# Sparse product's items rounded on ScalarE and subtracted on VectorE, its sixteen count scatters moved to the random-feature stage

### Which function is being tuned?

```python
# layer 1, the sparse product
W = jnp.zeros((1024, 1024)).at[dst_or_src_row, col].add(edge_weight)
x = x + xn @ W.T + bias + linear_attention(xn, Wq, Wk, Wv, Wo, bo)
x = x + int8_product(layernorm(x), rhs)
# layer 2
xn = layernorm(x)
h = xn @ W1.T + b
deg = 1 + count of edges per row
out = segment_sum(deg_inv_sqrt[row] * deg_inv_sqrt[col] * h[col], row)   # as a product with a matrix of edge counts
q, k, v = (xn @ Wq + bq), (xn @ Wk + bk), (xn @ Wv + bv)
q_prime, k_prime = ((elu(t @ random_matrix) + 1) / 16 for t in (q, k))
kv = einsum('bhsm,bhsd->bhmd', k_prime, v)
attention = einsum('bhsm,bhmd->bhsd', q_prime, kv) / normalizer
x = x + out + attention @ Wo + bo
x = x + top_2_of_8_experts(layernorm(x))
```

### What does the change do?

In the sparse stage GpSimd only completes the pairs of items and signals each; ScalarE rounds them and VectorE subtracts. VectorE splits items 2 and 3 ahead of the first eviction, and then two items behind each second eviction. The stage has no count scatters any more. The sixteen that it had go to the fa stage, which has two instead of one behind each of its first sixteen pieces. The numbers of scatters in the two stages between are the same as before.

```diff
                         for n in items:
                             pool.wait_ge(parts_in[n % 2], 16 * (n // 2) * len(parts))
+                            pool.sem_inc(completed, 1)
...
                         for n in range(0, count, 2):
                             for m in (n, n + 1):
-                                if n:
-                                    if m == n:
-                                        complete((n, n + 1), item_parts)
-                                    halve(m, m + 1, m - 1)
+                                if n and m == n:
+                                    complete((n, n + 1), item_parts)
                                 beside(pool, m)
...
+                        def round_items():
+
+                            for n in range(2, count):
+                                act.wait_ge(completed, n - 1)
+                                act.wait_ge(used, n + 1)
+                                act.copy(wh[:, n % SLOTS, :], raw[:, n % 2, :]).then_inc(cast, 1)
...
+                        if item_parts:
+                            round_items()
...
-                    if split_here:
+                    if item_parts:
+                        split_item(2)
+                        split_item(3)
+                        for n in range(count):
+                            evict(n // 4, n % 4)
+                            if n % 2 and n + 3 < count:
+                                split_item(n + 3)
+                                split_item(n + 4)
+                    elif split_here:
...
-        COUNT_SHARES = {"sparse": [2] * 8, "ffn8": [16] + [1] * 8, "vh": [3] * 16, "fa": [1] * 72}
+        COUNT_SHARES = {"sparse": [0] * 8, "ffn8": [16] + [1] * 8, "vh": [3] * 16, "fa": [2] * 16 + [1] * 56}
```

More of the change, by code:

```diff
@@ L959, in product @@
             cast, pool_cast = sem(name + "_item_cast"), sem(name + "_item_rounded")
+            completed = sem(name + "_items_completed")
             parts_in = [sem(f"{name}_item_parts{s}") for s in range(2)]
```

### Where does the old version spend its time?

The page is one execution under the profiler, slowest core; times in us unless marked ns, Lnnn a source line. Parts: engine busy times, 40 slices in busy tenths (PEclk is TensorE's granted clock), DMA queues, the critical chain, the costliest instruction groups (busy, mean ns, idle before and its releaser), DMA issues. The chain is left out here.

```text
span 2696.4 us, 32643 instructions
## 1 busy us (share of the span) xinstructions
PE 2215.2 (82%) x12525; PEld 1954.7 (72%) x12525; DVE 1082.4 (40%) x1465; ACT 539.3 (20%) x883; POOL 1288.6 (48%) x748
## 2 busy tenths in 40 slices
PE   5799979789476355599999999997598985699997
PEld 4799968579475344599976666664498985689897
DVE  5676738631213884511124545554612104111111
ACT  1322213320100101200023333433201012122221
POOL 2377778442353436656648888888123200111121
PEclk7899989889787577699999999998799975799999
DMA  7455556596652011243137777777522138487963
GB/s 275 156 114 117 107 151 155 55 145 97 123 93 48 1 39 32 62 125 71 32 119 229 237 235 239 231 231 232 182 106 83 70 110 351 149 280 259 323 209 55
DMA packets 250348, 399.68 MB, mean 148 GB/s; under 512 B 145511, under 2 KB 169854, under 8 KB 243330
## 3 DMA queue, kind: packets, MB, share of 16 engines
q1 hardware_dynamic: 69458, 251.84, 26.6%
q0 software_dynamic: 148512, 58.56, 14.7%
q10 hardware_dynamic: 32272, 87.87, 11.2%
HBM read 247.96 MB, written 149.54 MB: 147 GB/s over the span
## 5 line engine op out<-in xcount | busy, mean ns | idle before, releaser
L76 PE MATMUL ps<-rh,wh 128*128 128x418 f32 x1344 | 503.9, 375 | 131.5 <-DVE rl L1163 72.0
L77 PE MATMUL ps<-rl,wh 128*128 128x418 f32 x1344 | 481.6, 358 | 0.0
L78 PE MATMUL ps<-rh,wl 128*128 128x418 f32 x1344 | 480.8, 358 | 0.0
L210 POOL DMA_INDIRECT w_flat<-edge_weights x160 | 330.6, 2066 | 224.0 <-DMA w_flat<-edge_weights 138.9
L218 POOL DMA_INDIRECT cnt_flat<-edge_counts x160 | 326.2, 2039 | 228.9 <-DMA cnt_flat<-edge_counts 190.9
L76 PEld LDWEIGHTS ps<-rh,wh 128*128 128x128 f32 x1344 | 259.2, 193 | 186.9 <-issue 121.1
L76 PE MATMUL ps<-wh,rh 128*128 128x256 f32 x1280 | 365.6, 286 | 32.2 <-POOL rl L556 20.8
L77 PE MATMUL ps<-wl,rh 128*128 128x256 f32 x1280 | 364.1, 284 | 0.0
L78 PE MATMUL ps<-wh,rl 128*128 128x256 f32 x1280 | 364.0, 284 | 0.0
L76 PEld LDWEIGHTS ps<-wh,rh 128*128 128x128 f32 x1280 | 245.3, 192 | 33.8 <-issue 21.1
L77 PEld LDWEIGHTS ps<-rl,wh 128*128 128x128 f32 x1344 | 260.8, 194 | 7.0 <-issue 3.4
(11 more groups left out here) (314 smaller groups left out, 3621.7 us busy)
## 6 DMA issues: line engine op xcount, KB each, us to landing
raw<-moe SPq DMA_DIRECT2D x64, 512.0 KB, 5.2
moe_hi<-wh SPq DMA_DIRECT2D x64, 512.0 KB, 2.6
moe_lo<-wl SPq DMA_DIRECT2D x64, 512.0 KB, 4.1
expert_high<-moe_hi SPq DMA_DIRECT2D x16, 1376.0 KB, 16.0
expert_low<-moe_lo SPq DMA_DIRECT2D x16, 1376.0 KB, 20.3
w_flat<-wl POOLq DMA_DIRECT2D x4, 4096.0 KB, 38.9
raw<-w_flat POOLq DMA_DIRECT2D x24, 512.0 KB, 5.6
expert_high<-moe_hi SPq DMA_DIRECT2D x8, 1536.0 KB, 25.2
```

Of the source, the lines that this page charges most:

```text
L76: pe.matmul(out, lh, rh, start=first, stop=False)
L77: pe.matmul(out, lh, rl, start=False, stop=False)
L78: return pe.matmul(out, ll, rh, start=False, stop=last)
L210: pool.indirect_dma_start(out=w_flat[c][:, :], out_offset=bass.IndirectOffsetOnAxis(ap=self.w_index[:, t:t + 1], axis=0), in_=self.weight[ ...
```

### What were the times without the change?

| | |
|---|---|
| median of 3 runs | 2695.22 us (2693.1 to 2708.86) |
| profiled execution | 2698.24 us, its span 2696.4 us |
| TensorE, GpSimd, VectorE, ScalarE busy | 82%, 48%, 40%, 20% |
| 760 to 800 us (sparse): TensorE, GpSimd, VectorE, ScalarE busy | 29.09, 20.35, 5.98, 0.00 us of 40 |
| 1450 to 1500 us (fa): the same | 47.15, 44.48, 21.96, 19.99 us of 50 |
| 1600 to 1700 us (fa): the same | 97.06, 82.66, 52.54, 37.90 us of 100 |
| ScalarE rounding a row of 128 x 1254 in sparse | 4 in 4.65 us |
| first matmul of sparse, start of its last eviction | 707.68 us, 855.60 us |

### What happened to the run time?

Change in run time: +1.6%.

The changed kernel takes 2742.76 us (2739.79 to 2744.73) against 2696.4 us before on the same chip: 46.4 us more by the medians (1.7%). The ratios in this document, here 1.0158 with a 95% interval of 1.0131 to 1.0185, are worked out over all fast runs and so are not the quotient of the two medians. Its profiled span is 2742.1 us, against 2696.4.

A forecast was written before the change was run, and what follows sets the result against it. GpSimd was taken to set the pace in sparse and to have almost no slack in fa: 2695 - 33 + 62 = 2724 us, 2697 to 2750 in 8 of 10 cases; slower by over 1% 0.54.

The forecast's parts named there:

- Sparse: Sparse stage: GpSimd's loop sets the pace at 39.9 us a pair; 19 us leave it, last matmul about 33 us earlier.
- The round that stays: Sparse stage: plain load about 5 us, adding loads 20.9, rounding and subtractions about 3.5; together 29.5 against TensorE's 27.
- A full GpSimd: fa stage: GpSimd waits 49.2 us for matmuls, 38.2 of it once at the start, leaving 11 us of slack.
- each costs 5.1 us: fa stage: each second scatter waits 5.9 us for the first's landing, saves 0.8 us of later waiting; sixteen cost 82 us.
- The stage's end: fa stage: GpSimd ends 71 us later, 1964 us; with TensorE's tail ending about 1902 us before, fa grows by 62 us.
- The other side: fa stage: if both scatters of a piece land quickly, in 3.6 us, sixteen cost 45 us, stage grows 25, kernel 2687 us.

### Why was the prediction right, and which terms were too small?

The main cause: in the random-feature stage GpSimd's instruction stream is full, and each of the sixteen added scatters makes it stand until the scatter just issued has landed. With the second scatters sent to a matrix of their own, so that they don't wait, the stage took 540.3 us; with the wait 611.0 us; with the sixteen left out 531.8 us. The stage grew by 77.2 us and the sparse stage shrank by 35.8, and the kernel went from 2696.4 to 2742.76 us.

- **The forecast.** 2724 us, 2697 to 2750, slower as the likeliest case. The measured 2742.76 us lies in the range, 19 us over the centre. The direction and what each stage does came out; some sizes did not. The random-feature stage grew by 15.2 us more than the 62 forecast, the sparse stage shrank by 2.8 us more than the 33, and 4.6 us came from stretches where the change does nothing (up to sparse and between the two stages), which no run explains (in two traces of one chip, with the same code up to sparse, that stretch differed by 7 us).
- **Sparse.** Said: GpSimd's loop sets the pace, 19 us of halving and scatters leave it, and the last matmul comes 33 us sooner. Measured: 35.8 us. The round that stays was put at 29.5 us and measured 26.95. The adding loads were right: 20.7 us from the first one's issue to the rounding of the pair's second item (740.89 to 761.61), against the 20.9 read before. Too large were the two estimates behind them: the rounding and subtractions, put at 3.5 us, of which only the second item's rounding and subtraction stand in the cycle, 2.3 us (to 763.92), and the plain load, put at 5 us and measured 3.9 (to 767.84). The round is thus no longer than TensorE's 27.3 us a pair, and TensorE has no wait for an item left. The forecast also left out the clock: before, each item behind one of the three waits took 2 to 3 us longer, with matmuls 0.35 us apart at first instead of 0.19, about 7 us in all beside the 29.5 us of the waits.
- **Which half of the change gained there.** The forecast took the halving and the scatters out together. With the scatters moved alone the stage was 30.7 us shorter, with the rounding and subtraction moved alone 7.7 us, with both 35.8 us. With the halving moved, the four scatters of a pair, each waiting for the one before, held the loop for 14.5 us (755.63 to 770.12). The two halvings of a pair took 7 us of GpSimd's time, but one of them had covered a scatter's landing, and moving both shortened the round by 3.7 us.
- **A full GpSimd.** Said: the only slack in the random-feature stage is 11 us of waiting for matmuls. Measured: those waits fell to nothing, and with the doubled scatters behind the first sixteen pieces TensorE, which had not waited for a split item, waited 63.8 us. With the doubled scatters moved to the last sixteen pieces TensorE was not starved at all, and the kernel was still 38.3 us slower than before, as GpSimd ended nearly as late (587.2 us from its first to its last scatter, against 593.4) and TensorE stood 82.1 us at the barrier.
- **The step that was mis-sized: "each costs 5.1 us".** It was the median landing of 5.9 us less 0.8 us of saved waiting. The two scatters of a pair stand 6.62 us apart in the mean (5.16 to 7.99), 106 us for sixteen. The scatters behind them waited 3.1 us in all, and the sixteen single ones of before 13.8, so 10.7 us were saved. Net of both, (106.0 - 10.7) / 16 is 6.0 us each; with 11.0 us of slack used up that gives 84 us at GpSimd's end where 71 was said, and its first to last scatter grew by 91.9 us (501.5 to 593.4). The 7.6 us between, which the forecast has no term for, are 5.1 us of longer waits of the scatters behind the first sixteen pieces (52.3 to 57.4 us) and 2.4 us in which roundings waited for their load. Why a pair stands 6.62 us apart: the first scatter landed in 6.35 us in the median (4.9 to 7.7), and the second went out 0.3 us later. The scatters in the same sixteen places of the kernel before had landed in 5.3 us in the median, so the landing that mattered grew with the change. The first of a pair goes out just when SyncE stores the piece's halves and loads the next one, the second 6.6 us behind it, and the second landed in 3.7 us in the median. That the SyncE transfers are what delays the first fits this, but was not tried by itself; why the first landed later than the single ones of before stays open.
- **The stage's end.** Said: 62 us longer, since TensorE's tail now ends about 9 us behind GpSimd. Measured by GpSimd's first rounding of the next stage: 77.2 us, that is 91.9 less 14.7 us by which the gap from the last scatter to that rounding shrank (25.1 to 10.4). The 9 us were 5.7 too few, and that made up for part of the 20.9 us by which GpSimd's end was sized too small.
- **The other side.** Said: if both scatters of a pair land in 3.6 us, the kernel ends at 2687 us. Half of it came: the second ones landed in 3.7 us in the median. But what is waited for is the first one's landing, and no pair came so close: the smallest distance was 5.16 us.

The Trainium skill, "DMA: Bandwidth & Descriptors", section "Anatomy of one DMA — SWDGE (gpsimd) path", says that most of a small transfer's fixed time is the wait until the write is confirmed, and that any waiting on a semaphore is done on the issuing engine's side, before the transfer is dispatched. This case's trace agrees with the second: a scatter keeps GpSimd busy 2.0 us, lands after 3.5 us at the least, and GpSimd stands only where the next scatter waits for that landing. What the time to the landing is made of, no run here shows. The same page of the Trainium skill, in its "Rules for kernel authors", says that an accumulating transfer beside another access of the same bytes needs the earlier one's semaphore. That is why the wait can't simply be dropped, and no run here tried it on shared bytes.

### What carries over to other kernels?

Price a chained transfer by where it stands: behind other work that covers its landing it costs its issue, directly behind its predecessor it costs the predecessor's whole landing, here 6.6 us against 2.3. So don't put two links of such a chain behind one another where the issuing engine is full; spread them one to a gap, or give them destinations that need not wait for each other (the run that did so left the second matrix out of the result, so adding the two up is not in its time). Before moving work into a stage, look for the engine whose waits there sum to nearly nothing, even if it is busy only 83 to 89% of the time: the rest can be waits that grow with the work. What was at stake in the choice of the stage: with the sixteen scatters left out altogether the changed kernel took 33.9 us less than the kernel before. No run here tried another stage for them.

### What did the runs show of the hardware?

- Rounding 128 x 1024 values took 1.04 us on GpSimd and 1.05 on ScalarE; the subtraction took 2.33 us on GpSimd and 1.23 on VectorE. The Trainium skill, "GPSIMD Engine Reference", in its opening says that VectorE is roughly twice as fast in ordinary elementwise arithmetic; for the subtraction this trace agrees, a factor of 1.9. No run here has VectorE round an item.
- The granted clock followed the starving: 0.75 to 0.77 of full speed while TensorE was busy 26 to 29 of 50 us, 1.00 while it was busy 47. In the sparse stage before, after 10.9 us of waiting the matmuls of 128 x 418 started every 0.35 us for 4.3 us and then every 0.19 us.
- Sixteen scatters into a separate matrix, with the same bytes, made the stage 8.5 us longer, though 16 x 2.3 = 37 us were added to GpSimd's stream. Against the run with the sixteen left out, 9.9 us went into its waits for matmuls, 5.1 us into waits for earlier landings (55.9 to 50.8 us), and 13.0 us into the gap between the last scatter and the next stage's first rounding (24.0 to 11.0).
- A scatter that went out beside SyncE's three transfers of up to 512 KB landed in 6.35 us in the median of sixteen, the one 6.6 us behind it in 3.7 us. In the same places of the kernel before, with one scatter each, it was 5.3 us.
